# A graph network's dense stage: norm shifts on GpSimd, another order of TensorE's and ScalarE's work, index tables loaded first

## The edit

In `dense`, the shift of three of the norms (minus mean times 1/sigma, for x, y and s) is made by GpSimd in two operations behind its power, instead of by VectorE in one. The lists of stages of all four engines are reordered: TensorE has `turn_ends` and `terms_of_ends` side by side at the end of its list, and the lags of its other stages are one higher; ScalarE has `copy_ends` directly behind `norm_ends`; GpSimd has `rstd_of_ends` at its end with lag 0 instead of second with lag 1. In `prepare`, the 25 loads are split: 15 are issued by ScalarE's queue, and SyncE's queue issues the 9 index tables first and then the other 10; VectorE waits for the two sets in two places.

```diff
--- before.py
+++ after.py
@@ -245,7 +245,7 @@
         w_in, tab_in, tab_set = sem("w_in"), sem("tab_in"), sem("tab_set")
         ident_set, ones_set, prev_set = sem("ident_set"), sem("ones_set"), sem("prev_set")
         dv, beta_ps, tr_ps, dst_out = sem("dv_step"), sem("beta_ps"), sem("tr_ps"), sem("dst_out")
-        prev_in = sem("prev_in")
+        prev_in, m_in = sem("prev_in"), sem("m_in")
         lnb = sb("lnb", [P, KC])
         lnb_cols = sb("lnb_cols", [P, KC, P])
         k.w1, k.w2 = sb("w1", [P, KC, HC]), sb("w2", [P, MC, D + 2])
@@ -276,42 +276,45 @@
         def row(a):
             return a.rearrange("(a n) -> a n", a=1)
 
-        n_w = 25
+        w_loads = [
+            (k.w1[:, :, :], g_w1.rearrange("(c p) n -> p c n", p=P)),
+            (lnb[:, :], ln_b.rearrange("(c p) -> p c", p=P)),
+            (b1row[:, :], g_b1.partition_broadcast(P)),
+            (k.w2[:, :, 0:D], g_w2.rearrange("(c p) n -> p c n", p=P)),
+            (k.att2[:, 0, :], att_src2.rearrange("a c -> (a c)").partition_broadcast(P)),
+            (k.att2[:, 1, :], att_dst2.rearrange("a c -> (a c)").partition_broadcast(P)),
+            (b2row[:, :], g_b2.partition_broadcast(P)),
+            (w1n[:, 0, :], g_w1[1:P + 1, :]),
+            (w1n[0:P - 1, 1, :], g_w1[P + 1:D, :]),
+            (lnwn[:, 0:1], ln_w[1:P + 1].rearrange("(p a) -> p a", a=1)),
+            (lnwn[0:P - 1, 1:2], ln_w[P + 1:D].rearrange("(p a) -> p a", a=1)),
+            (lnw0[:, :], ln_w[0:1].partition_broadcast(P)),
+            (w1row0[:, :], g_w1[0:1, :].rearrange("a n -> (a n)").partition_broadcast(P)),
+            (att[:, 0, :], att_src1.rearrange("h c -> (h c)").partition_broadcast(P)),
+            (att[:, 1, :], att_dst1.rearrange("h c -> (h c)").partition_broadcast(P)),
+        ]
+        m_loads = [
+            (mb2row[:, :], m_b2.partition_broadcast(P)),
+            (mw1row0[:, :], m_w1[0:1, :].rearrange("a n -> (a n)").partition_broadcast(P)),
+            (mw1n[:, 0, :], m_w1[1:P + 1, :]),
+            (mw1n[0:P - 1, 1, :], m_w1[P + 1:D, :]),
+            (mw1n[P - 1:P, 1, :], row(m_b1)),
+            (k.mw2[:, :, :], m_w2.rearrange("(c p) n -> p c n", p=P)),
+            (k.mw1[:, :, :], m_w1.rearrange("(c p) n -> p c n", p=P)),
+            (k.gamma[:, :], gamma.partition_broadcast(P)),
+            (k.beta[:, :], beta.partition_broadcast(P)),
+            (k.mb1_col[:, :], m_b1.rearrange("(c p) -> p c", p=P)),
+        ]
+
+        @block.scalar
+        def _(act):
+            with nc.allow_non_contiguous_dma(reason="columns of gains"):
+                for to, of in w_loads:
+                    act.dma_start(to, of).then_inc(w_in[0], 16)
 
         @block.sync
         def _(sp):
-            with nc.allow_non_contiguous_dma(reason="columns of gains, last rows"):
-                loads = [
-                    (k.w1[:, :, :], g_w1.rearrange("(c p) n -> p c n", p=P)),
-                    (k.w2[:, :, 0:D], g_w2.rearrange("(c p) n -> p c n", p=P)),
-                    (k.mw1[:, :, :], m_w1.rearrange("(c p) n -> p c n", p=P)),
-                    (k.mw2[:, :, :], m_w2.rearrange("(c p) n -> p c n", p=P)),
-                    (lnb[:, :], ln_b.rearrange("(c p) -> p c", p=P)),
-                    (att[:, 0, :], att_src1.rearrange("h c -> (h c)").partition_broadcast(P)),
-                    (att[:, 1, :], att_dst1.rearrange("h c -> (h c)").partition_broadcast(P)),
-                    (b1row[:, :], g_b1.partition_broadcast(P)),
-                    (b2row[:, :], g_b2.partition_broadcast(P)),
-                    (k.gamma[:, :], gamma.partition_broadcast(P)),
-                    (k.beta[:, :], beta.partition_broadcast(P)),
-                    (k.att2[:, 0, :], att_src2.rearrange("a c -> (a c)").partition_broadcast(P)),
-                    (k.att2[:, 1, :], att_dst2.rearrange("a c -> (a c)").partition_broadcast(P)),
-                    (w1n[:, 0, :], g_w1[1:P + 1, :]),
-                    (w1n[0:P - 1, 1, :], g_w1[P + 1:D, :]),
-                    (mw1n[:, 0, :], m_w1[1:P + 1, :]),
-                    (mw1n[0:P - 1, 1, :], m_w1[P + 1:D, :]),
-                    (lnwn[:, 0:1], ln_w[1:P + 1].rearrange("(p a) -> p a", a=1)),
-                    (lnwn[0:P - 1, 1:2], ln_w[P + 1:D].rearrange("(p a) -> p a", a=1)),
-                    (lnw0[:, :], ln_w[0:1].partition_broadcast(P)),
-                    (w1row0[:, :], g_w1[0:1, :].rearrange("a n -> (a n)").partition_broadcast(P)),
-                    (mw1row0[:, :], m_w1[0:1, :].rearrange("a n -> (a n)").partition_broadcast(P)),
-                    (mb2row[:, :], m_b2.partition_broadcast(P)),
-                    (mw1n[P - 1:P, 1, :], row(m_b1)),
-                    (k.mb1_col[:, :], m_b1.rearrange("(c p) -> p c", p=P)),
-                ]
-                assert len(loads) == n_w
-                for to, of in loads:
-                    sp.dma_start(to, of).then_inc(w_in[0], 16)
-
+            with nc.allow_non_contiguous_dma(reason="columns of biases, last rows"):
                 sp.wait_ge(tab_set[0], 1)
                 full = (T - 1) * P
                 tables = [
@@ -327,6 +330,8 @@
                 ]
                 for to, of in tables:
                     sp.dma_start(to, of).then_inc(tab_in[0], 16)
+                for to, of in m_loads:
+                    sp.dma_start(to, of).then_inc(m_in[0], 16)
 
                 sp.wait_ge(dv[0], 1)
                 sp.dma_start(k.dst_dram[:, :], rows_f[:, 1, :]).then_inc(dst_out[0], 16)
@@ -399,7 +404,7 @@
             v.tensor_copy(k.last_idx[:, :], k.psum[2][:, 0:T])
             link(v.tensor_copy(k.dst_col[:, :], k.psum[3][:, 0:T]))
 
-            dve.wait_ge(w_in[0], n_w * 16)
+            dve.wait_ge(w_in[0], len(w_loads) * 16)
             for c in range(KC):
                 v.tensor_copy(lnb_cols[:, c, :], lnb[:, c:c + 1].broadcast_to([P, P]))
             link(v.tensor_copy(betaw[:, :], b1row[:, :]))
@@ -415,6 +420,7 @@
                 link(v.tensor_reduce(k.w2[:, :, D + j], att2_prod[:, :, :], AX_X, ALU.add))
             v.memset(row_b[:, 1, :], 0.0)
             link(v.tensor_tensor(row_b[:, 0, 0:D], k.psum[5][:, 0:D], b2row[:, :], ALU.subtract))
+            dve.wait_ge(m_in[0], len(m_loads) * 16)
             v.tensor_copy(row_b[:, 1, 0:D], mb2row[:, :])
             for j in range(2):
                 link(v.tensor_tensor(att2_prod[:, j, :], row_b[:, 0, 0:D], k.att2[:, j, :], ALU.mult))
@@ -1004,7 +1010,7 @@
     ctx, sb, sem = phase(nc, "dense")
     with ctx:
         x_in, ones_set = sem("x_in", 4), sem("ones_set")
-        st = {n: tuple(sem(f"{n}_{m}") for m in ("sums", "ve", "rstd", "shift")) for n in "xyvs"}
+        st = {n: tuple(sem(f"{n}_{m}") for m in ("sums", "ve", "rstd", "shift", "prod")) for n in "xyvs"}
         xn_set, xn_turned, x1_turned = sem("xn_set"), sem("xn_turned"), sem("x1_turned")
         xt_hi_set, xt_lo_set, zt_hi_set, zt_lo_set, hid_ps, hid_hi_set, hid_lo_set = (
             [sem(f"{n}{j}") for j in range(2)]
@@ -1252,9 +1258,9 @@
                                          start=(c == 0), stop=(c == KC - 1), tile_position=(0, 32 * j))
                 last.then_inc(terms_ps.at(item), 1)
 
-            each_group(pe, (0, turn_x), (0, turn_ends), (1, gat1(2)), (0, terms_of_ends), (4, mlp_out(1)),
-                           (3, mlp_hidden(1)), (0, gat1(1)), (4, mlp_out(0)), (0, gat1(0)), (3, mlp_hidden(0)),
-                           (0, gat1(3)), (2, turn_x1), (1, gat2(1)), (1, gat2(0)))
+            each_group(pe, (1, turn_x), (2, gat1(2)), (5, mlp_out(1)), (4, mlp_hidden(1)), (1, gat1(1)),
+                           (5, mlp_out(0)), (1, gat1(0)), (4, mlp_hidden(0)), (1, gat1(3)), (3, turn_x1),
+                           (2, gat2(1)), (2, gat2(0)), (0, turn_ends), (0, terms_of_ends))
 
         @block.scalar
         def _(act):
@@ -1357,8 +1363,8 @@
                     .then_inc(terms_set.at(item), 1)
 
             each_group(act, (3, norm_y), (0, norm_x), (1, exp_of(0)), (1, exp_of(3)), (4, hi_of_hidden(0)),
-                            (3, hi_of_x1(0)), (3, hi_of_x1(1)), (1, elu_hi_of(1)), (0, norm_ends), (2, copy_h2(1)),
-                            (1, elu_hi_of(0)), (0, copy_ends), (0, hi_of_x(1)), (6, norm_s), (0, copy_terms),
+                            (3, hi_of_x1(0)), (3, hi_of_x1(1)), (1, elu_hi_of(1)), (0, norm_ends), (0, copy_ends),
+                            (2, copy_h2(1)), (1, elu_hi_of(0)), (0, copy_terms), (0, hi_of_x(1)), (6, norm_s),
                             (0, hi_of_x(0)), (1, exp_of(2)), (2, copy_h2(0)), (1, elu_hi_of(3)), (1, elu_hi_of(2)),
                             (0, exp_of(1)), (3, hi_of_hidden(1)))
 
@@ -1378,6 +1384,13 @@
                     after(pool, st[n][1], item, 0)
                     pool.tensor_tensor(rstd[n][s][0:p, :], ve[n][s][0:p, :], k.half[0:p, :], ALU.pow)\
                         .then_inc(st[n][2].at(item), 1)
+                    if n != "v":
+                        after(pool, st[n][2], item, 0)
```

(29 more changed lines are left out.)

## The program it belongs to

```python
def _gat_conv(x, edge_index, W, att_src, att_dst, bias, heads, out_ch, concat):
    ...  # self loops are added
    h = (x @ W).reshape(n, heads, out_ch)
    e = leaky_relu(sum(h * att_src)[src] + sum(h * att_dst)[dst], 0.2)
    alpha = softmax of e over the edges of each dst
    out = segment_sum(h[src] * alpha[..., None], dst)
    return out + bias

h = layernorm(x) * ln_w + ln_b
h = elu(_gat_conv(h, ..., W1, heads=8, out_ch=64, concat=True))
x = layernorm(x + _gat_conv(h, ..., W2, heads=1, out_ch=256, concat=False))

aggr = segment_sum(relu(x[src] + edge_attr), dst)
z = x + aggr
h = relu(z @ W1 + b1) @ W2 + b2
x = layernorm(x + (layernorm(x + relu(h)) * gamma + beta))
```

## The kernel as it stood

| | |
|---|---|
| time before, median of 3 runs (lowest to highest) | 3573.64 us (3573.59 to 3578.17) |
| the profiled execution: its time, its span | 3573.93 us, 3572.2 us |
| mean granted clock of TensorE | 0.947 |
| busy: TensorE (PE), VectorE (DVE), ScalarE (ACT), GpSimd (POOL) | 3049.9, 2921.3, 2273.9, 2385.9 us |
| TensorE busy from 30 to 60 us, 60 to 90, 90 to 150 | 6.57, 0.00, 39.87 us |
| TensorE busy from 600 to 1100 us | 500.00 us |

### One profiled run, no edit

The page is one execution under the profiler, slowest core; times in us unless marked ns, Lnnn a source line. Parts: engine busy times, 40 slices in busy tenths (PEclk is TensorE's granted clock), DMA queues, the critical chain, the costliest instruction groups (busy, mean ns, idle before and its releaser), DMA issues. The chain is left out here.

```text
span 3572.2 us, 67543 instructions
## 1 busy us (share of the span) xinstructions
PE 3049.9 (85%) x18733; PEld 2612.4 (73%) x18733; DVE 2921.3 (82%) x5785; ACT 2273.9 (64%) x4514; POOL 2385.9 (67%) x2430
## 2 busy tenths in 40 slices
PE   0799999999999999999999992699999701658996
PEld 0688888888888888888888881588888601327775
DVE  3588888888888888888888886899999755757887
ACT  0677777777777777777777771355656401765554
POOL 0577777777777777777777761366666573767886
PEclk8899999999999999999999996899999955999999
DMA  1333333343333334334333421244344333865443
GB/s 51 113 128 126 136 138 132 128 145 133 125 138 136 132 129 145 132 125 138 135 132 130 144 101 53 72 117 120 119 122 123 95 100 91 274 223 151 147 151 98
DMA packets 292090, 458.18 MB, mean 128 GB/s; under 512 B 34680, under 2 KB 206987, under 8 KB 291800
## 3 DMA queue, kind: packets, MB, share of 16 engines
q1 hardware_dynamic: 259068, 374.80, 32.0%
q0 software_dynamic: 32928, 82.38, 6.9%
HBM read 205.01 MB, written 259.62 MB: 130 GB/s over the span
## 5 line engine op out<-in xcount | busy, mean ns | idle before, releaser
L1389 POOL TENSOR_TENSOR dense_elu_lo<-dense_elu,dense_elu_hi 128x512 fp32r<-128x512 f32 x392 | 519.6, 1334 | 256.7 <-ACT dense_elu_hi L1322 256.5
L1208 PE MATMUL bank<-w_part,dense_elu_lo 128*128 128x256 f32 x1568 | 441.7, 282 | 0.0
L1207 PE MATMUL bank<-w_part,dense_elu_hi 128*128 128x256 f32 x1568 | 441.3, 281 | 0.0
L1206 PE MATMUL bank<-w_part,dense_elu_hi 128*128 128x256 f32 x1568 | 441.2, 281 | 0.0
L1379 POOL TENSOR_TENSOR dense_ve_rstd_shift<-dense_ve_rstd_shift,minus_half 128x4 f32<-128x4 f32 x392 | 399.2, 1018 | 32.7
L1171 PE MATMUL bank<-dense_xt_hi,w1n_part 128*128 128x512 f32 x784 | 319.7, 408 | 5.1 <-DVE dense_xt_lo L1463 4.7
L1172 PE MATMUL bank<-dense_xt_lo,w1n_part 128*128 128x512 f32 x784 | 310.7, 396 | 0.0
L1173 PE MATMUL bank<-dense_xt_hi,w1n_part 128*128 128x512 f32 x784 | 310.2, 396 | 0.0
L1322 ACT ACTIVATE dense_elu_hi<-dense_elu 128x512 fp32r<-128x512 f32 x392 | 246.7, 630 | 94.7 <-DVE dense_elu L1483 94.7
L1207 PEld LDWEIGHTS bank<-w_part,dense_elu_hi 128*128 128x128 f32 x1568 | 296.0, 189 | 8.7
L1208 PEld LDWEIGHTS bank<-w_part,dense_elu_lo 128*128 128x128 f32 x1568 | 297.2, 190 | 0.0
(11 more groups left out here) (323 smaller groups left out, 10240.2 us busy)
## 6 DMA issues: line engine op xcount, KB each, us to landing
dense_x<-in_x SPq DMA_DIRECT2D x97, 512.0 KB
h_dram<-dense_h SPq DMA_DIRECT2D x97, 512.0 KB, 3.8
x_dram<-dense_y SPq DMA_DIRECT2D x97, 512.0 KB, 3.3
out<-dense_v SPq DMA_DIRECT2D x97, 512.0 KB, 3.1
ht_dram<-dense_ends_t SPq DMA_DIRECT2D x98, 256.0 KB, 2.1
gat_messages_ht<-ht_dram SPq DMA_DIRECT2D x98, 256.0 KB
x_own_dram<-dense_edge_ends SPq DMA_DIRECT2D x98, 128.0 KB, 2.8
ends_dram<-gat_messages_ends SPq DMA_DIRECT2D x98, 128.0 KB, 1.7
```

The costliest lines, as they stand in the source:

```text
L1206: pe.matmul(part, hi[:, m, 2 * q + r, :], w[0][:, m, 0:D], start=False, stop=False)
L1207: pe.matmul(part, hi[:, m, 2 * q + r, :], w[1][:, m, 0:D], start=False, stop=False)
L1208: last = pe.matmul(part, lo[:, m, 2 * q + r, :], w[0][:, m, 0:D], start=False, stop=(r == 1 and m == chunks - 1))
L1389: pool.tensor_tensor(elu_lo[s][:, m, :, 0:p], elu[s][:, m, :, 0:p], elu_hi[s][:, m, :, 0:p].bitcast(F32), ALU.subtract)\
```

## Timing with the edit

Change in run time: +2.4%.

The changed kernel takes 3661.76 us, median of 4 runs (3658.15 to 3669.17), against 3573.61 us of the kernel before, median of 4 runs beside it: the ratio is 1.0243, with a 95% interval of 1.023 to 1.0256. It is slower by 88 us.

The account below looks back on a forecast made before the run. TensorE was taken to set the pace of the dense stage. The 3573.6 us before, plus 84 for TensorE's hole, less 18 at the start, gave 3640 us; the forecast was 3638 us, range 3585 to 3675.

Parts of the forecast that it names:

- The bound: Dense stage: TensorE sets the pace at about 20.3 us a group, so shorter work on other engines gains nothing.
- The hole's size: Dense stage: TensorE stands still between transposes and terms until ScalarE's copy arrives, 0.86 us a group, +84 us.
- The start: Beginning: with tables first and weights on two queues, the weights' wait ends VectorE's idling at 25 to 35 us; gain 18 us.
- GpSimd's work costs nothing: Dense stage: GpSimd's six added small operations, 1.5 us on top of 15.0 us a group, stay under 20.3, costing nothing.
- The other side: Dense stage: slack hidden by the records' busy share absorbs TensorE's hole, only the start counts: about 3555 us; faster 0.18.

## Looking back

### Why the prediction was right

**The main cause.** The change puts TensorE's terms directly behind the transposes whose copy by ScalarE they read. TensorE, which had no gap in its records before, then stands still behind the transposes for about 1 us in each of 98 groups (1.07 us in every other one, 0.96 us in those between): its busy time in 500 us of the dense stage fell from 500.00 to 479.64 us. TensorE's new list alone, in the kernel before, cost 99.8 us (3676.81 against 3577.0); the same list with the terms moved 2.3 us of work further down took 3576.23 us against 3574.31, which is no clear difference. With the terms moved in the changed kernel, and ScalarE's copy of the terms' result moved behind its norm to fit, the time was 3562.23 us instead of 3661.76, all other parts of the change kept, and a group took 20.64 us instead of 21.71.

**The bound.** The prediction held that TensorE sets the pace and that shorter work elsewhere gains nothing. That stands: VectorE lost three operations a group and nothing was gained from it in the version without the hole, where TensorE is busy for 500.00 of 500 us as before. (A group took 20.65 us before, where the prediction had 20.3; nothing hung on it.)

**The hole's size.** It was put at 0.86 us a group, +84 us, by taking ScalarE's start from the trace before: 0.95 us from the end of the transposes to the terms, less 0.09 us of idle time that was there already. The step is right, and the term was too small. The groups grew by 1.06 us each, 103.4 us over the stage in the traces. Two things make the difference. In every other group of the trace after, ScalarE's copy starts 0.78 us behind the start of the transposes (817.10 to 817.88), where before it was 0.64 us (2064.84 to 2065.48), and the hole there is 1.07 us; in the groups between it is 0.96 us, as forecast. In these groups the transposes themselves first wait 0.30 us for VectorE's low part of the hidden layer, a wait that the prediction didn't have. Why this wait came is not shown.

**The start.** The gain was put at 18 us: the wait for the weights would be the one that ends VectorE's idle time, between 25 and 35 us. That wait did come last, but the weights were used only from 37.06, 14.3 us earlier than before (51.31), while the index tables were used from 27.84 instead of 46.57. The loads alone gave 17.9 us (3559.15 against 3577.0), within 11 to 23 us by the noise, and 15.9 us at the first group's copy of the ends in the trace. In the whole change that copy came only 12.1 us earlier (its weights were used 1.6 us later than with the loads alone, at 37.06 against 35.46), and what follows the last group's copy took 3.9 us longer, so that 8.2 us were left of the 18. Both terms missed to the same side: the forecast was 3638 us, +64, and 3661.76 us, +88, were measured.

**GpSimd's work costs nothing.** This step was argued from busy time alone (15.0 us a group and 1.5 more, under 20.3), and it failed as a rule. The 1.5 us were right: GpSimd's busy time rose from 15.3 to 16.8 us a group. But in the kernel before, with the shifts on GpSimd and nothing else changed, the time was 3627.42 us against 3577.0, 50.4 us slower, though GpSimd was busy for only 391 of 500 us. In that trace GpSimd's power for the ends comes later, and VectorE's two-column operation behind it meets a long GpSimd subtraction: it took 1243 ns on average instead of 360. TensorE waits 0.35 us a group for a low part that VectorE makes later. That this collision is the cause is read from the trace and wasn't tested by itself. In the changed kernel's order the step is true: the version without the hole, shifts and all, ran at 3562.23 us with groups as long as before, and the sum of the loads' gain and the hole's cost, 3573.6 + 99.8 - 17.9 = 3655.5 us, leaves 6 us of the 3661.8 open. So in this step the prediction was lucky: the new lists keep the shifts harmless, which it hadn't looked at. Which of the lists does that was not run.

**The other side.** That the records' full busy share hid slack was the strongest way to a faster kernel. There was none to be used: new waits of TensorE, about 1.1 us a group, made each group 1.06 us longer (21.71 against 20.65).

**Two readings of the experiments that fell.** After the terms alone were moved in the changed kernel (3789.78 us) it seemed that the rest of the change had its own loss of about 100 us behind the hole. It had none: ScalarE waited up to 1.5 us for the terms ahead of the copies of x, and putting `copy_terms` two places later took the time back to 3562.23 us. VectorE's two-column operation on the ends, at 2128 ns against 538 in the version that came back, may have had a part in the 3789.78 us; how large a part is not shown. And a loop's length worked out in a chain with several waits (21.8 us a group) was more than a microsecond too long, as a group took 20.64 us: it took over the waits and collisions of one trace, and in the other kernel these were shorter.

### What to carry to other kernels

Where one engine is busy without a gap, read every pair of its neighbouring stages: if the second needs what another engine makes of the first, the copy and two semaphores are paid in full, once a step, and own work has to stand between them. When such a stage is moved, move its partner on the other engine too, or that engine waits in its place, ahead of what others need. An engine's spare busy share doesn't make an added operation free; look at what stands behind it in order and would be late, and at whether it pushes a long GpSimd operation onto a short one of VectorE.

### What was not expected of the hardware

A VectorE operation on two columns, 0.16 us long when alone, ends with the GpSimd operation that it meets. In the changed kernel:

```profile
829.93 2.20 POOL L1411 TENSOR_TENSOR dense_x1b<-dense_y,beta 128x1024 f32<-128x1024 f32 x1
830.22 1.93 DVE L1554 TENSOR_SCALAR dense_ends_ve<-dense_ends_sums 128x2 f32<-128x2 f32 x1
```

VectorE's ends at 832.15 and GpSimd's at 832.13. Over 500 us this group took 1249 ns on average, against 162 ns in the kernel before and 538 ns in the version without the hole. The Trainium skill, SBUF — State Buffer, "Who interferes with whom", says that an operation of VectorE in a two-port mode, or with two inputs in SBUF beside a GpSimd operation that reads SBUF, shares one port pair with GpSimd, and that the one that issues second is blocked for the whole of the other's instruction. The trace agrees: here the ends are 0.02 us apart, and in the kernel with the shifts alone moved to GpSimd those of such a pair (810.03 and 810.02) are 0.01 us apart. That the operation of the changed kernel, which has one input, ran in a two-port mode is not shown. What such a collision costs the kernel was not run by itself; the account of the 50 us above is read from the trace.

How long the issue of a load holds its queue doesn't follow from the load alone. The two loads of a column of gains (`lnwn`) held ScalarE's queue for 12.0 us and the broadcast of one value (`lnw`) for 9.7 us, against 8.8 and 5.2 us on SyncE's queue before. But the load of two columns of `lnb`, near the head of the queue, took 0.5 us, and the load of one row of biases took 8.08 us in the changed kernel and 0.29 us in the kernel before:

```profile
1.21 0.49 ACTq L313 DMA_DIRECT2D prepare_lnb<-in_L_gnn_ln_b  x1
...
20.40 8.08 SPq L334 DMA_DIRECT2D prepare_mw1n<-in_L_gnn_b  x1
```

```profile
33.78 0.29 SPq L313 DMA_DIRECT2D prepare_mw1n<-in_L_gnn_b  x1
```

Most loads of 256 KB were issued in about 0.45 us. What makes an issue long is not shown here; the same load took 8.08 and 0.29 us at two places in the order.
